# An attention kernel's gathers, long operations and copies set out anew by banks

## The chip, the cores and the metric

The kernel runs on the eight cores of one Trainium2 chip, a share of the samples on each, with no exchange between cores. The time is device microseconds of the slowest core. Cores 0 to 3 are die 0, cores 4 to 7 die 1.

## The reference

A recommendation model on 2048 samples, 256 on each core. A sample has 13 dense numbers and 26 indices into tables of 1250 rows of 64 (indices above are clamped), so F = 39 fields of E = 64. Three attention layers with 8 heads of 8 follow, then two multilayer nets and a sigmoid.

```python
def _interact(x, wq, wv, wr):
    q = einsum('bfe,oe->bfo', x, wq).reshape(b, f, H, d)
    v = einsum('bfe,oe->bfo', x, wv).reshape(b, f, H, d)
    attn = softmax(einsum('bihd,bjhd->bhij', q, q) / d ** 0.5)
    out = einsum('bhij,bjhd->bihd', attn, v).reshape(b, f, e)
    return relu(out + einsum('bfe,oe->bfo', x, wr))

all_input = concatenate([dense[:, :, None] * dense_embed, sparse_embed[arange(26), sparse]], axis=1)
att = all_input                      # b x 39 x 64
for i in range(3):
    att = _interact(att, att_wq[i], att_wv[i], att_wr[i])
return sigmoid(all_input @ lin_w.T + dnn(all_input) + att_dnn(att))   # 2496-1024-512-256-1 twice
```

## The kernel before

**Stages.** `attention_stage` is one block in which each engine runs its own program; `dense_stage` is a second block behind a barrier. The change is in the first, but for one constant of a wait in the second.

**Tiling.** A core's samples are in 11 chunks of 24 samples, the last of 18. A chunk in one layer is a *unit*: u = 0 to 32, unit u is chunk u % 11 of layer u // 11. A chunk is 8 groups of 3 samples (3 x 39 = 117 rows). The scores are worked on in *banks*, 172 in all: three parts of 4 heads, in one of four PSUM banks of `psS`. A unit has 5.33 banks (the last of a layer 4); `start(u)` is its first part, so it begins in bank `start(u)`/3.

**A bank.** PE makes the scores (L535), DVE the maximum of each row and head `m` (L642), DVE or POOL spreads it over a diagonal matrix `m_diag` (L332; POOL takes every odd bank, and all of them from `DIAG_ON_POOL` on), PE subtracts it by a matmul with `ones_block` (L544), ACT takes the exponential (L697), and PE multiplies by the values (L571), two banks behind. PE goes in steps of two banks.

**A unit.** Beside the banks of earlier units, a unit goes through these, each on its engine and at a bank that a function of u gives:

- in layer 1, POOL gathers rows of the tables (L236, `gather_one`), PE turns them (L278, `pe_turn`), ACT takes them into `x` (L299), DVE adds the dense fields.
- ACT makes the high half of x (`act_high`, L312), DVE the low half (`dve_low`, L318), PE projects (`pe_project`, L287), ACT copies the result to `qr` (L345) and writes the queries to DRAM (`write_q`); SP reads them back in two layouts, `q_bd` in three DMAs (L256) and `q_heads` in four (L260): `read_q`.
- PE makes the values (L293) and ACT spreads them in three operations (L353).
- when the unit's mixing is done (`mixed_at`), DVE turns the result (L359), takes reciprocals of the sums a bank later (L362), POOL normalises (`pool_norm`, L365), DVE turns it back into `o_back` (`dve_turn_back`, L371, two banks behind the reciprocals), SP copies that in six DMAs to `o_dense` (`move_o`, L271), DVE adds the residual (`dve_add`, L375), ACT takes the relu in two operations (L380), which is x of the next layer.
- in layer 1, SP copies x into `x_pair` (`w_ring` and `wide`) in four DMAs a chunk (`pair_chunk`) for the dense stage.

**What sets the order.** Every engine runs its program in order, and each waits on semaphores. `vector_heads` and `scalar_heads` put the long operations into the programs of DVE and ACT: in bank b, DVE first does what is in part 0 (reciprocals, turning back), then the bank's `m`, then the add (part 1). Waits that count below:

- `dve_turn_back(u)` waits for `normed` of its unit and for the landing of the six DMAs of `move_o(u-1)`, as both use `o_back`.
- `move_o(u)` waits for `turned_back` of unit u and `res_added` of unit u-1, as `o_dense` has one buffer.
- `read_q(j)` waits for the queries to be written and for the scores of unit j-2 to be done (`s_done` at `start(j-1)`/3, rounded up).

SP's program goes by units, in the order of its queue: `move_o(u-2)`, `read_q(u+2)`, `pair_chunk(u+2)`. Its DMAs are issued one behind the other. POOL issues 24 gathers (four chunks of six) ahead of bank 0, and the other 42 one a bank, in banks 0 to 41.

Of the kernel before, what the change touches and what calls it, by code (L numbers as in the profile page):

```python
# [17 lines left out]
I32 = mybir.dt.int32  # L18
ALU = mybir.AluOpType
# [4 lines left out]
P = 128  # L24
E = 64
# [10 lines left out]
TURN_SAMPLES = 4  # L36
TURNS_X = CHUNK // 2 // TURN_SAMPLES
GATHERS = 2 * TURNS_X
# [31 lines left out]
def build_kernel(nc, a, out):  # L70
    B = out.shape[0]
    ND, NS = a["embed"].shape[1], a["sparse"].shape[0] // TURN_SAMPLES
# [47 lines left out]
def attention_stage(nc, keep, sem, a, filled, ident, lin_w, w_ring, w0_in, x_pair, x_paired):  # L120
    ND, NS = a["embed"].shape[1], a["sparse"].shape[0] // TURN_SAMPLES
# [4 lines left out]
    T, TS = PACK * F, TURN_SAMPLES * NS  # L126
# [16 lines left out]
    EARLY, DIAG_ON_POOL = 24, 42  # L143
# [11 lines left out]
    with ExitStack() as ctx:  # L155
        sb = lambda name, shape, dt=F32: ctx.enter_context(nc.sbuf_tensor(name, shape, dt))
        psum = lambda name, shape: ctx.enter_context(nc.psum_tensor(name, shape, F32))

        idx_in = sb("idx_in", [TS, CHUNKS * GATHERS], I32)
        idx_f = sb("idx_f", [TS, CHUNKS * GATHERS])  # L160
        wrap = sb("wrap", [TS, CHUNKS * GATHERS])
        rows = sb("rows", [TS, CHUNKS * GATHERS], I32)
        base = sb("table_base", [TS, 1])
# [16 lines left out]
        xt = [sb(f"xt{s}", [TS, TURNS_X, 2, E]) for s in range(XT_RING)]  # L180
# [49 lines left out]
        def gather_one(pool, n):  # L230

            c, g, half = n // GATHERS, n % GATHERS // 2, n % 2
            if n % GATHERS == 0 and c >= XT_RING:
# [6 lines left out]
        def pair_chunk(sp, c):  # L240
            for half in range(2):
                copy_pair(sp, x_pair[half], x[c].rearrange("p g s f -> p (g s f)"), half, PACK * filled[c] // 2,
                          PACK * G4 * c, F, x_paired[c % 2])
# [54 lines left out]
        def act_take(act, u):  # L298
            nc.scalar.activation(x[u % X_RING].rearrange("p g s f -> p (g s) f")[:, :, ND:F],  # L299
                                 psP[:, B, 0:TURNS_X * TS].rearrange("p (n f) -> p n f", f=NS), ACT.Copy).then_inc(x_taken, 1)  # L300

# [100 lines left out]
        steps = -(-start(slots) // (2 * HALF)) * 2  # L402
        first = lambda u: layer(u) == 0

        def added(u):

            return u - LAG if 0 <= u - LAG < units else None
# [15 lines left out]
        def at(b, when):  # L423
            return next((u for u in range(first_slot, slots) if when(u) == b), None)
# [4 lines left out]
        for b in range(0, steps, 2):  # L429
# [3 lines left out]

        cut = mixed_at(units - 1) + 1
# [3 lines left out]
        def vector_heads(dve, b, part):  # L438

            u = at(b - 1, mixed_at)  # L440
            if part == 0 and u is not None and 0 <= u < units:
# [4 lines left out]
            u = at(b - 3, mixed_at)  # L446
            if part == 0 and u is not None and 0 <= u < units:
# [4 lines left out]
            u = at(b, add_at)  # L452
            k = None if u is None else added(u)
# [694 lines left out]
```

## Time and profile before

| | |
|---|---|
| three runs | 605.38, 605.56, 606.49 us, median 605.56 |
| profiled execution | 605.18 us, span of its slowest core (7) 602.9 us |
| spans of the cores | 580.8 to 602.9 us; die 0 median 583.9, die 1 600.9 |
| busy share on core 7 | PE 82%, PE's weight loads 72%, DVE 65%, ACT 59%, POOL 44% |
| attention stage | to 414 us, then the dense stage |

The page cuts the span into 40 slices of 15 us, a digit for the busy tenths:

```profile
PE   0228877768797999989999999994688998999996
DVE  4415587587575887858797777765968968444430
ACT  2225546565565687867887878764943449344443
POOL 5835776676554666666666666664000000000000
PEclk9998999998987999999999999997699999899999
```

The first two slices are the start (constants, first gathers, first projections), slices 4 to 13 are layer 1, 14 to 27 layers 2 and 3, the rest the dense stage, in which POOL has nothing. `PEclk` is the clock granted to TensorE in tenths of full speed.

### The profile page before, as it was taken

What the parts mean: (1) busy time and instruction counts of PE and PEld (TensorE: products, weight loads), DVE (VectorE), ACT (ScalarE), POOL (GpSimd) and SP (SyncE); (2) the same over time, 40 slices, a digit from 0 to 9 for tenths busy, and PEclk for the clock granted to TensorE, in tenths of its full rate; (3) what the DMA queues carried; (4) which work ended last, traced back from release to release, by engine and by line L of the source; (5) the groups of instructions that cost most, each with busy time, mean ns of one, the idle gap of its engine ahead of it and who ended that gap; (6) DMA issues with size and microseconds to landing.
All of it is one profiled execution on the core that took longest, in us unless ns stands there. A gap on an engine that the chain in (4) does not pass through costs nothing. (4 is left out here: it accounts for less than half of the span.)

```text
span 602.9 us, 16930 instructions; the slowest of 8 cores (580.8 to 602.9 us)
## 1 busy us (share of the span) xinstructions
PE 493.1 (82%) x6955; PEld 434.7 (72%) x6955; DVE 393.4 (65%) x536; ACT 355.9 (59%) x594; POOL 264.0 (44%) x254
## 2 busy tenths in 40 slices
PE   0228877768797999989999999994688998999996
PEld 0227766657576878777877888883687997799995
DVE  4415587587575887858797777765968968444430
ACT  2225546565565687867887878764943449344443
POOL 5835776676554666666666666664000000000000
PEclk9998999998987999999999999997699999899999
DMA  6415546556443445574444453530089688394000
GB/s 121 77 41 116 119 97 142 117 111 142 100 112 90 107 106 123 165 188 114 100 110 109 111 113 99 115 84 19 0 275 321 196 175 284 108 330 173 1 1 0
DMA packets 89839, 74.02 MB, mean 123 GB/s; under 512 B 63175, under 2 KB 80200, under 8 KB 87522
## 3 DMA queue, kind: packets, MB, share of 16 engines
q1 hardware_dynamic: 79682, 62.79, 40.5%
q10 hardware_dynamic: 7968, 8.39, 4.9%
q0 software_dynamic: 2112, 1.77, 1.9%
q8 instruction: 54, 0.88, 0.6%
q14 instruction: 23, 0.19, 0.1%
HBM read 47.91 MB, written 8.07 MB: 93 GB/s over the span
## 5 line engine op out<-in xcount | busy, mean ns | idle before, releaser
L332 POOL TENSOR_TENSOR m_diag<-m,minus_diag 117x468 fp32r<-117x468 f32 x151 | 161.4, 1078 | 129.4 <-DVE m L642 129.2
L535 PE MATMUL psS<-q_heads,q_bd 128*117 128x156 f32 x1032 | 177.3, 308 | 13.7 <-ACT e_sb L697 7.6
L535 PEld LDWEIGHTS psS<-q_heads,q_bd 128*117 128x117 f32 x1032 | 156.0, 186 | 23.6 <-ACT e_sb L697 10.8
L642 DVE TENSOR_REDUCE m<-psS 117x12 f32<-117x468 f32 x172 | 106.3, 624 | 64.2 <-PE psS L535 53.7
L960 PE MATMUL ps<-xT,w_part 128*128 128x256 f32 x960 | 125.5, 291 | 17.6 <-DVE w_part L887 15.4
L960 PEld LDWEIGHTS ps<-xT,w_part 128*128 128x128 f32 x960 | 120.0, 196 | 23.3 <-DVE w_part L887 16.3
L697 ACT ACTIVATE e_sb<-psS 117x468 f32<-117x468 f32 x172 | 91.5, 563 | 51.5 <-PE psS L544 28.4
L544 PE MATMUL psS<-m_diag,ones_block 117*117 117x468 f32 x172 | 83.7, 486 | 13.3 <-POOL m_diag L332 12.7
L236 POOL DMA_INDIRECT xt<-in_table,rows x66 | 69.9, 1060 | 20.0 <-issue 15.7
L353 ACT ACTIVATE v_sb<-psP,is_sample 117x512 f32<-117x512 f32 x99 | 60.8, 685 | 28.1 <-PE psP L293 19.4
L883 ACT ACTIVATE w_part<-w_ring 128x1280 fp32r<-128x1280 f32 x32 | 40.6, 1270 | 61.3 <-PE ps L960 54.1
L887 DVE TENSOR_TENSOR w_part<-w_ring,w_part 128x1280 fp32r<-128x1280 f32 x32 | 47.7, 1490 | 44.2 <-ACT w_part L883 44.0
L571 PEld LDWEIGHTS psO<-e_sb,v_sb 117*32 117x32 f32 x4128 | 48.5, 110 | 34.1 <-issue 31.6
L571 PE MATMUL psO<-e_sb,v_sb 117*32 117x39 f32 x4128 | 61.2, 203 | 10.6 <-issue 10.4
L318 DVE TENSOR_TENSOR x_part<-x,x_part 64x468 fp32r<-64x468 f32 x66 | 45.1, 684 | 34.5 <-ACT x_part L312 32.5
L287 PE MATMUL psP<-x_part,wqr_part 128*128 128x468 f32 x132 | 39.7, 426 | 28.9 <-DVE x_part L318 25.1
L345 ACT ACTIVATE qr<-psP 128x468 f32<-128x468 f32 x66 | 33.7, 563 | 32.7 <-PE psP L287 29.0
L375 DVE TENSOR_TENSOR o_dense<-o_dense,qr 64x936 f32<-64x936 f32 x33 | 49.7, 1506 | 2.4 <-DMA o_dense<-o_back 1.4
L287 PEld LDWEIGHTS psP<-x_part,wqr_part 128*128 128x128 f32 x132 | 24.2, 204 | 33.8 <-DVE x_part L318 26.1
L380 ACT ACTIVATE x<-o_dense 64x468 f32<-64x468 f32 x66 | 39.6, 600 | 14.7 <-DVE o_dense L375 14.2
L365 POOL TENSOR_TENSOR o_normed<-o_turned,recips 128x480 f32<-128x480 f32 x33 | 36.1, 1095 | 26.1 <-DVE recips L362 25.9
L544 PEld LDWEIGHTS psS<-m_diag,ones_block 117*117 117x117 f32 x172 | 31.6, 184 | 20.1 <-POOL m_diag L332 19.6
(61 smaller groups left out, 408.0 us busy)
## 6 DMA issues: line engine op xcount, KB each, us to landing
q_heads<-q_rows SPq DMA_DIRECT2D x132, 78.0 KB
w_ring<-in_dnn_w SPq DMA_DIRECT2D x8, 1280.0 KB, 12.4
w_ring<-in_att_w SPq DMA_DIRECT2D x8, 1280.0 KB, 14.6
q_rows<-qr ACTq DMA_DIRECT2D x66, 117.0 KB
q_bd<-q_rows SPq DMA_DIRECT2D x99, 78.0 KB
o_dense<-o_back SPq DMA_DIRECT2D x186, 39.0 KB
w_ring<-x SPq DMA_DIRECT2D x19, 117.0 KB
wide<-x SPq DMA_DIRECT2D x19, 117.0 KB
```

The lines of the kernel that those rows point to most:

```text
L236: nc.gpsimd.indirect_dma_start(out=xt[c % XT_RING][:, g, half, :], out_offset=None, in_=a["table"], in_offset=bass.IndirectOffsetOnAxis(ap ...
L287: last = nc.tensor.matmul(psP[:, half, 0:XN], wqr_part[:, part, layer * P:(layer + 1) * P], x_part[:, half, :], start=(part == HI), stop=( ...
L332: engine.tensor_tensor(m_diag[:, b % RING], m[:, b % RING, :].unsqueeze(2).to_broadcast([T, HEADS, F]), minus_diag[0:T, :].unsqueeze(1).to ...
L353: nc.scalar.activation(dst, src, ACT.Copy, scale=is_sample[0:T, k:k + 1]).then_inc(v_spread, 1)
L375: nc.vector.tensor_tensor(flat(mixed), o_dense[E:P].rearrange("p s x -> p (s x)"), flat(qr[u % QR_RING][E:P]), ALU.add).then_inc(res_added, 1)
L535: last = nc.tensor.matmul(psS[0:T, b % RING, j * HC:(j + 1) * HC], q_bd[u % Q_RING][:, hf, g].rearrange("p s f -> p (s f)"), q_heads[u % Q ...
L544: nc.tensor.matmul(psS[0:T, b % RING, 0:HALF * HC], ones_block[0:T, 0:T], m_diag[:, b % RING].rearrange("p h f -> p (h f)"), start=False, ...
L571: last = nc.tensor.matmul(psO[32 * q:32 * q + 32, hf, g * F:(g + 1) * F], v_sb[:, u % V_RING, g % G4 * 2 + g // G4, hf * QUADS + q, :], e_ ...
L642: nc.vector.tensor_reduce(m[:, b % RING, :], psS[0:T, b % RING, 0:HALF * HC].rearrange("p (h f) -> p h f", h=HEADS), AX_X, ALU.max).then_i ...
L697: nc.scalar.activation(e_sb[:, k % E_RING].rearrange("p h f -> p (h f)"), psS[0:T, k % RING, 0:HALF * HC], ACT.Exp, scale=SCALE) \
L887: nc.vector.tensor_tensor(w_part[:, i % 2, LO, 0:chunks(i)], raw_piece(i), w_part[:, i % 2, HI, 0:chunks(i)].bitcast(F32), ALU.subtract).t ...
L960: last = nc.tensor.matmul(ps[:, tile % 4, 0:B], w_part[0:k, i % 2, wp, c - j * KH, :], xT[0:k, xp, c, :], start=(c == 0 and m == 0), stop= ...
```

## The change

- **Gathers.** A chunk has 2 x 12 x 26 rows. They come in five gathers of up to 128 rows instead of six of 104: four full ones and one for the two rests of 56. PE turns them in two transposes of 128 columns and two matmuls with columns of the identity, instead of three transposes of 104. The host lays out indices and table bases accordingly (`by_gather`).
- **Their order.** Ten gathers at once, a wait of POOL for `x_turned` of two chunks, five more, then bank 0; the other 40 one a bank in banks 0 to 39. All diagonals are POOL's from bank 40 on instead of 42.
- **Places of the long operations.** `turn_at`, `values_at`, `spread_at`, `high_at`, `low_at`, `project_at`, `copy_at` get new banks. In layer 1 the values move to the turn's step (behind project and turn on PE), their spread two banks behind, projecting is always two banks behind the turn. On DVE `dve_turn_back` and `dve_add`, and on ACT `act_relu`, each go to the first bank that has none of the other long operations of that engine. The move's bank is one behind the later of `dve_turn_back(u)` and `dve_add(u-1)`, and the add's three or more behind the move.
- **SP's program** goes by banks: the move in its bank, and `read_q` of unit u+2 in the bank of `turn_at(u+1)`; in one bank the move of that bank comes before the read.
- **Pair copies** once for two chunks (24 DMAs instead of 44).

Cut to its core:

```diff
-TURN_SAMPLES = 4
-TURNS_X = CHUNK // 2 // TURN_SAMPLES
-GATHERS = 2 * TURNS_X
+GATHERS = 5
...
-    EARLY, DIAG_ON_POOL = 24, 42
+    EARLY, DIAG_ON_POOL = 3 * GATHERS, 40
...
             nc.gpsimd.indirect_dma_start(
-                out=xt[c % XT_RING][:, g, half, :], out_offset=None, in_=a["table"],
+                out=xt[c % XT_RING][:, n % GATHERS, :], out_offset=None, in_=a["table"],
...
-            for g in range(TURNS_X):
-                last = nc.tensor.transpose(psP[:, B, g * TS:(g + 1) * TS],
-                                           xt[c % XT_RING][:, g, :, :].rearrange("p b e -> p (b e)"),
-                                           ident[0:TS, 0:TS])
+            for g in range(FULL):
+                nc.tensor.transpose(psP[:, B, g * P:(g + 1) * P],
+                                    xt[c % XT_RING][:, 2 * g:2 * g + 2, :].rearrange("p b e -> p (b e)"), ident[:])
+            for half in range(2):
+                last = nc.tensor.matmul(psP[E * half:E * half + E, B, FULL * P:XR], xt[c % XT_RING][:, 2 * FULL, :],
+                                        ident[:, E * half:E * half + REST], start=True, stop=True)
...
-        values_at = lambda u: (start(u) + 2 if starting(u) else start(u + 1) - 6) // HALF // 2 * 2
-        turn_at = lambda u: (start(u) + 0) // HALF // 2 * 2
-        project_at = lambda u: (start(u) + (10 if starting(u) else 0)) // HALF // 2 * 2
-        split_at = lambda u: turn_at(u) + 1 if starting(u) else project_at(u) - (2 if u + 2 != CHUNKS else 1)
-        add_at = lambda u: -(-start(u) // HALF) + 1
+        turn_at = lambda u: start(u) // HALF // 2 * 2
+        values_at = lambda u: turn_at(u) if starting(u) else (start(u + 1) - 6) // HALF // 2 * 2
+        spread_at = lambda u: values_at(u) + (2 if starting(u) else 1)
+        high_at = lambda u: turn_at(u) + (1 if starting(u) else -4)
+        low_at = lambda u: high_at(u) + 1
+        project_at = lambda u: turn_at(u) + (2 if starting(u) else 0)
+        copy_at = lambda u: project_at(u) + 1
+        read_at = lambda u: turn_at(u + 1) if u >= 0 else project_at(u) + 3
         mixed_at = lambda u: -(-(start(u + 1) + 2 * HALF) // (2 * HALF)) * 2 + 1
+        def first_free(bank, taken):
+            while bank in taken:
+                bank += 1
+            taken.add(bank)
+            return bank
+        on_vector = {mixed_at(u) for u in range(units)} | {low_at(u) for u in range(-2, units - 2)}
+        on_scalar = {w(u) for w in (spread_at, high_at, copy_at) for u in range(-2, units - 2)}
+        back_bank = [first_free(mixed_at(u) + 3, on_vector) for u in range(units)]
+        for u in range(units):
+            move_bank.append(max(back_bank[u], add_bank[-1] if u else 0) + 1)
+            add_bank.append(first_free(move_bank[u] + 3, on_vector))
+            relu_bank.append(first_free(add_bank[u] + 1, on_scalar))
...
-                for u in range(first_slot, units):
-                    if u >= 2:
-                        move_o(sp, u - 2)
-                    j = u + 2
+                for b in range(read_at(first_slot), cut - 3):
+                    u = at(b, move_at, all_units)
+                    if u is not None and u < units - 2:
+                        move_o(sp, u)
+                    u = at(b, read_at)
+                    j = units if u is None else u + 2
                     if j < units:
                         sp.wait_ge(q_out[j % 2], Q_OUT * (j // 2 + 1))
...
                             sp.wait_ge(s_done, -(-start(j - Q_RING + 1) // HALF))
                         read_q(sp, j)
-                    if j < CHUNKS:
+                    if j < CHUNKS and (j % 2 == 1 or j == CHUNKS - 1):
                         sp.wait_ge(x_taken, j + 1)
                         sp.wait_ge(x_dense, j + 1)
-                        pair_chunk(sp, j)
+                        pair_chunks(sp, j - j % 2, j)
                     if u in (15, 16):
                         load_w0(sp, a, w_ring, w0_in, u - 15)
...
                 for n in range(EARLY):
+                    if n == 2 * GATHERS:
+                        pool.wait_ge(x_turned, 2)
                     gather_one(pool, n)
```

## Rows read from the trace of the kernel before

**Rows 1.** Waits of PE, core 7, 50 to 205 us: us, times, longest.
```profile
PE psO L571 <- issue: 10.4, 22, 1.2
PE psS L544 <- POOL m_diag L332: 7.8, 6, 2.8
PE psP L287 <- DVE x_part L318: 7.1, 4, 2.5
PE psS L535 <- DMA q_heads<-q_rows: 4.1, 2, 3.7
...
PE psP L278 <- DMA xt<-in_table,rows: 1.7, 2, 1.3
```

**Rows 2.** Waits of PE, core 7, 205 to 414 us.
```profile
PE psS L544 <- POOL m_diag L332: 4.8, 9, 0.7
```

**Rows 3.** Waits of DVE, core 7, whole span.
```profile
DVE o_back L371 <- DMA o_dense<-o_back: 6.4, 4, 3.1
```

**Rows 4.** Windows, core 7; columns in the first line.
```profile
core 7: us, PE busy (x) PEld busy (x) DVE busy (x) ACT busy (x) POOL busy (x), PEclk, DMA share, GB/s
50.00:205.00 155.00, 122.08 (x1956) 104.21 (x1956) 104.27 (x145) 91.98 (x169) 96.19 (x90) 0.94 0.51 114
205.00:414.00 209.00, 195.22 (x3704) 167.40 (x3703) 161.43 (x231) 157.88 (x289) 138.45 (x132) 1.00 0.47 115
190.90:196.50 5.60, 5.60 (x48) 4.80 (x48) 2.06 (x4) 2.78 (x5) 1.95 (x2) 0.50 0.18 51
```

**Rows 5.** Timeline, core 7: start, us, line, operation, [idle before <-releaser].
```profile
35.57 0.98 POOL L236 DMA_INDIRECT xt<-in_table,rows  x1 [0.27 <-issue]
...
38.25 0.44 ACT L299 ACTIVATE x<-psP 128x312 f32<-128x312 f32 x1 [7.37 <-remote]
```

**Rows 6.** Timeline, core 1, 4 to 50 us.
```profile
24.77 0.44 ACT L299 ACTIVATE x<-psP 128x312 f32<-128x312 f32 x1
...
36.89 0.98 POOL L332 TENSOR_TENSOR m_diag<-m,minus_diag 117x468 fp32r<-117x468 f32 x1
```

**Rows 7.** Timeline, core 7, 180 to 192 us.
```profile
180.11 4.82 SPq L271 DMA_DIRECT2D o_dense<-o_back  x6
...
185.03 1.97 SPq L256 DMA_DIRECT2D q_bd<-q_rows  x3
...
186.48 0.85 DVE L371 STREAM_TRANSPOSE o_back<-o_normed 128x640 f32<-128x640 f32 x1 [2.77 <-DMA o_dense<-o_back]
...
187.03 1.99 SPq L260 DMA_DIRECT2D q_heads<-q_rows  x4
...
190.89 1.39 PE L535 MATMUL psS<-q_heads,q_bd 128*117 128x156 f32 x4 [3.68 <-DMA q_heads<-q_rows]
```

**Rows 8.** Timeline, core 7, 233 to 239 us.
```profile
233.24 0.96 PE L535 MATMUL psS<-q_heads,q_bd 128*117 128x156 f32 x6
...
237.04 0.97 PE L535 MATMUL psS<-q_heads,q_bd 128*117 128x156 f32 x6
...
238.07 0.96 PE L535 MATMUL psS<-q_heads,q_bd 128*117 128x156 f32 x6
```

**Rows 9.** Timeline, core 1, 239 to 243 us.
```profile
239.17 0.85 DVE L371 STREAM_TRANSPOSE o_back<-o_normed 128x640 f32<-128x640 f32 x1 [2.45 <-DMA o_dense<-o_back]
239.94 0.61 DVE L642 TENSOR_REDUCE m<-psS 117x12 f32<-117x468 f32 x1
...
240.57 1.13 DVE L375 TENSOR_TENSOR o_dense<-o_dense,qr 64x936 f32<-64x936 f32 x1
...
240.62 2.84 POOL L332 TENSOR_TENSOR m_diag<-m,minus_diag 117x468 fp32r<-117x468 f32 x2 [2.86 <-DVE m L642]
...
242.59 0.47 PE L544 MATMUL psS<-m_diag,ones_block 117*117 117x468 f32 x1 [2.37 <-POOL m_diag L332]
```

**Rows 10.** Issues of the moves, core 7: duration ns min/median/max, first and last start us.
```profile
L271 SPq DMA_DIRECT2D o_dense<-o_back x186: 468/579/1747, 77.8 to 414.2; - x186
```

**Rows 11.** Gathers on POOL, from the page: busy, mean ns, idle before.
```profile
L236 POOL DMA_INDIRECT xt<-in_table,rows x66 | 69.9, 1060 | 20.0 <-issue 15.7
```

More of the change, by code:

```diff
@@ L124, in attention_stage @@
     K0 = F * E
-    T, TS = PACK * F, TURN_SAMPLES * NS
+    T = PACK * F
+    XR = CHUNK // 2 * NS
+    FULL = XR // P
+    REST = XR - FULL * P
+    assert GATHERS == 2 * FULL + 1 and REST <= E
     HF = GROUPS * F
@@ L179, in attention_stage @@
         v_sb = sb("v_sb", [T, V_RING, GROUPS, H, 32])
-        xt = [sb(f"xt{s}", [TS, TURNS_X, 2, E]) for s in range(XT_RING)]
+        xt = [sb(f"xt{s}", [P, GATHERS, E]) for s in range(XT_RING)]
         q_bd = [sb(f"q_bd{s}", [P, HALVES, GROUPS, PACK, F]) for s in range(Q_RING)]
@@ L420, in attention_stage, with at @@
+        assert all(add_at(u) < copy_at(u + QR_RING - 2) for u in range(units - QR_RING))
         first_slot = -2
         first_step = turn_at(first_slot)
-        def at(b, when):
-            return next((u for u in range(first_slot, slots) if when(u) == b), None)
+        def at(b, when, own=range(first_slot, slots)):
+            return next((u for u in own if when(u) == b), None)
+        all_units = range(units)
         edges = [start(u) for u in range(units + 1)]
         mixed_before = {b: 0 for b in range(first_step, 1, 2)}
-        for b in range(0, steps, 2):
+        for b in range(0, -(-start(slots) // (2 * HALF)) * 2, 2):
@@ L438, in vector_heads @@
         def vector_heads(dve, b, part):
-            u = at(b - 1, mixed_at)
-            if part == 0 and u is not None and 0 <= u < units:
+            u = at(b - 1, mixed_at, all_units)
+            if part == 0 and u is not None:
                 dve.wait_ge(o_copied, u + 1)
@@ L445, in vector_heads @@
                 dve_recip(dve)
-            u = at(b - 3, mixed_at)
-            if part == 0 and u is not None and 0 <= u < units:
+            u = at(b, back_at, all_units)
+            if part == 0 and u is not None:
                 dve.wait_ge(normed, u + 1)
@@ L460, in pool_heads @@
         def pool_heads(pool, b):
-            u = at(b - 1, mixed_at)
-            if u is not None and 0 <= u < units:
+            u = at(b - 1, mixed_at, all_units)
+            if u is not None:
                 pool.wait_ge(recip_done, u + 1)
@@ L468, in scalar_heads @@
         def scalar_heads(act, b):
-            u = at(b - 6, mixed_at)
-            if u is not None and units - 2 <= u < units:
+            u = at(b, move_at, all_units)
+            if u is not None and u >= units - 2:
                 move_o(act, u)
-            u = at(b - 1, add_at)
-            k = None if u is None else added(u)
+            k = at(b, relu_at, all_units)
             if k is not None:
@@ L576, in _ @@
                         last.then_inc(mix_done, len(due))
-                    u = at(b, values_at)
-                    if u is not None and 0 <= u + 1 < units:
-                        pe.wait_ge(qr_copied, 2 * min(u + (2 if starting(u) else 3), units))
-                        pe_values(pe, u + 1, layer(u + 1))
                     u = at(b, project_at)
@@ L601, in _ @@
                         pe_turn(pe, c)
+                    u = at(b, values_at)
+                    if u is not None and 0 <= u + 1 < units:
+                        pe.wait_ge(qr_copied, 2 * min(u + (2 if starting(u) else 3), units))
+                        pe_values(pe, u + 1, layer(u + 1))
             @block.vector
@@ L614, in _ @@
                 dve.wait_ge(idx_step, 4)
-                nc.vector.tensor_scalar(rows[:], wrap[:], base[:, 0:1], None, ALU.add).then_inc(idx_step, 1)
+                nc.vector.tensor_tensor(rows[:].rearrange("p (c g) -> p c g", g=GATHERS),
+                                        wrap[:].rearrange("p (c g) -> p c g", g=GATHERS),
+                                        base[:].unsqueeze(1).to_broadcast([P, CHUNKS, GATHERS]), ALU.add) \
+                  .then_inc(idx_step, 1)
                 def clear_queries(s):
@@ L836, in high_rows @@
                 for k in range(2):
-                    act.wait_ge(x_paired[k], PAIR * len(range(k, CHUNKS, 2)))
+                    act.wait_ge(x_paired[k], PAIR * len(range(k, -(-CHUNKS // 2), 2)))
             if n == 1 and part < Q:
@@ L1086, in _, with by_gather @@
                             low_piece(dve, n * SPLITS + PIECES + 2 + t)
+def by_gather(rows):
+    full = rows.shape[-1] // P
+    rest = rows.shape[-1] - full * P
+    out = np.zeros((P,) + rows.shape[1:-1] + (GATHERS,), dtype=rows.dtype)
+    for half in range(2):
+        for g in range(full):
+            out[..., 2 * g + half] = np.moveaxis(rows[half, ..., g * P:(g + 1) * P], -1, 0)
+        out[E * half:E * half + rest, ..., 2 * full] = np.moveaxis(rows[half, ..., full * P:], -1, 0)
+    return out
 def lay_out(inputs):
```

52 lines of the change are left out of this document (27 added, 25 removed).

## The prediction, written before the change was run

> **What bounds the kernel now.** I read first the page's slices and engine shares: only in the attention stage (to 414 us) does the change touch anything, and the two MLPs behind it keep their 189 us. Then the windows of the slowest core, 7. In layer 1 (50 to 205 us, 57 banks) PE is busy 122.08 of 155 us [rows 4]: 2.7 us a bank. In layers 2 and 3 (205 to 414) it is busy 195.22 of 209 us [rows 4]: 1.8 to 1.9 us a bank. So there a step of two banks takes 3.8 us (scores start at 233.24 and 237.04 [rows 8]) with almost no slack on PE: each stall put there goes into the end. In layer 1 there are 155 - 122 = 33 us of idle time, and the waits of PE name them: 10.4 us of "issue" between small matmuls, 7.8 for POOL's diagonals, 7.1 for `x_part`, 4.1 for queries that SP read late, 1.7 for gathered rows [rows 1]. Last the timelines around each wait. At the start core 7 takes its first gathered rows (L299) at 38.25 after 7.37 us of idle time marked "remote", while a POOL gather still runs at 35.57 [rows 5]; core 1 does the same at 24.77 [rows 6]. That is 13.5 us later, and the quickest core's span is 22 us shorter.
>
> **The waits that set the order.** PE needs DVE's maxima `m` of each bank. DVE runs in program order, and `turn_back(u+1)` (L371) stands ahead of the next `m` and waits until the six DMAs of `move_o(u)` have landed. `move_o(u)` needs `turn_back(u)` and `add(u-1)`, and it stands in SP's queue. Before, at least four banks lie between the last of these two and `turn_back(u+1)`; the wait still shows 4 times, 6.4 us in all [rows 3].
>
> **Part 1: moves, adds and reads by banks (the term that decides).** I wrote out both tables. After the change `add(u-1)` goes into the first free bank of DVE from `move(u-1)`+3, the move one bank behind it, and `turn_back(u+1)` keeps its bank. For u = 11, 14, 17, 21, 24, 27 this gives add(u-1), move, turn_back(u+1) in banks a, a+1, a+2: (72, 73, 74), (88, 89, 90), (104, 105, 106), (124, 125, 126), (140, 141, 142), (156, 157, 158). In the same bank a SP also has `read_q` for unit u+4, *ahead* of the move, and that waits for the scores of bank a+1 to be done (s_done = start(u+3)/3 rounded up; read 15 in bank 72 waits for 74 banks). From the start of the scores of bank a:
> - the scores of a+1 start at +1.03 (238.07 - 237.04) and are done at +2.0 [rows 8]; 0.1 to the read.
> - the read's seven DMAs occupy SP 4.0 us (185.03 to 189.02) [rows 7].
> - six moves at 0.579 and 0.03 between them: 3.65 us [rows 10]; 4.82 in a slow case [rows 7].
> - from the last issue to the end of DVE's wait 1.55 us (184.93 to 186.48) [rows 7]. Sum: +11.3.
> - `turn_back(u+1)` would be due at one step, 3.8, plus the scores of bank a+2, 0.97, plus its `m`, 0.61 [rows 8, 9]: +5.4.
>
> DVE therefore waits D = 5.9 us. Of that PE has some cover. When DVE waited 2.45 [rows 9], `m` ended at 240.55 and POOL began at 240.62; a diagonal alone takes 0.98 [rows 6], so PE could have gone on at 241.6. PE's work had ended 2.37 before 242.59, at 240.22: 1.4 us, which is D - 1.05. So 4.85 us a unit, **six times 29.1**. Outside that pattern, by the same working with their own banks: unit 9 (62, 63, 64; the read ahead needs the scores of 62 alone, so 1.03 less) 3.8, unit 20 (120, 121, 122; the read needs no later scores than those of 119) 1.75, unit 8 (56, 57, 58) 1.1: 6.7. In layer 1 a step is 5.4 us and hides more: unit 7 (53, 54, behind read 10 in 52) 3.85, unit 1 2.0, unit 6 1.1: 7.0. Move 14 stands behind the load of a weight tile: one issue more is 0.6 [rows 10], six slow moves more would be 4.8 [rows 7]; I take the middle, 2.5. Sum of part 1: **45.3**. The bounds: if the stalls land in time that PE spends waiting anyway (33 of 155 us in layer 1, next to none later) they cost 25; if the moves go at the slow row's 4.82, another 1.2 each for ten units, 57.
>
> POOL's two diagonals from 240.62 take 2.84 us [rows 9], where one takes 0.98 [rows 6], while DVE's add with two SBUF inputs runs (240.57, 1.13 us) [rows 9]. The Trainium skill, "SBUF — State Buffer", section "Who interferes with whom", says that such a pair on the port shared by GpSimd and DVE excludes each other for whole instructions; the row agrees (2.84 against 1.96), and it is why core 1's PE wait was 2.37 and not 1.4. After the change the add isn't right behind turn_back in the six units, so I leave that out; priced in by the rule it would be 6 x 5.8 = 34.9 instead of 29.1.
>
> **Part 2: what the same tables give back.** Reads stand ahead of moves and a unit earlier, so the 4.1 us for `q_heads` go [rows 1]: the late one (PE idle 3.68 to 190.89) came because six moves (180.11, 4.82) stood ahead of the read [rows 7]. What is late next is the move, counted above. One long operation a bank: the diagonals waited 7.8 us in pile-ups of DVE and POOL work; I take 4 of it and 2 of the 4.8 in layers 2 and 3 [rows 1, 2] (bounds 0 and 12.6). `low` right after `high`: only 1.7 of the 7.1 for `x_part`, since nine units of layer 1 keep `high`, `low` and `project` within three banks (bounds 0 and 7.1). Gather pauses: 55 issues for 66, of the 10.4 us of "issue" 1.5 (bounds 0 and 10.4) [rows 1, 11]. Sum 9.2, with q_heads **13.3**.
>
> **Part 3: gathers and the start.** A gather costs POOL 1.06 us for 104 rows [rows 11]. With 128 rows it costs between 1.06 and 1.06 x 128/104 = 1.30; so 58 to 72 us for 55, against 69.9. POOL is busy 96 of 155 us in layer 1 [rows 4]: either hides. The burst ahead of bank 0 falls from 24 gathers to 10 + 5, the five behind the wait for the second turn. If "remote" is what a burst does to the other engines of that die [rows 5], it mostly goes: 9 us of bank 0's delay on core 7 (of the 13.5 us by which the take is later, 7.37 of them one marked wait; bounds 0 and 13.5). The diagonal of bank 1 on core 1 ran at 36.89 behind gathers [rows 6]; POOL is free earlier and take and high now stand before the spread: 3 more (bounds 0 and 4: the diagonal was some four POOL instructions of 0.98 to 1.06 late). Against that chunk 3's last gather is issued in bank 4, and its turn is in step 4; chunks 4 and 6 have one bank. By the row for late gathered rows (1.3 at most, 1.7 for two [rows 1]) I charge 2 (bounds 0 and 5). Start and gathers: **10 gained**.
>
> **At nothing.** Two transposes and two small matmuls for three transposes: one instruction more in each of 11 turns, at 0.16 us as in the scores (0.97 for six [rows 8]) 2 us of PE if none hid, beside 33 us of idle time; they are in layer 1. Pair copies: 24 DMAs for 44, 20 x 0.579 = 11.6 us of SP's queue, which isn't the bound there; a copy of two chunks moves as many bytes. The `x_paired` wait of relu comes two chunks late but the relu is later too. The diagonal of bank 40 goes from DVE to POOL: 1 us on an engine with 59 us idle in that window [rows 4]. The values (PE, four matmuls) stay in the same step in layer 1, behind project and turn, or come one earlier, and their spread on ACT waits a bank longer: ACT is busy 92 of 155 us [rows 4], bounds -1 and 1. The index arithmetic works on 55 columns instead of 66. Relus and adds move later by 2 to 5 banks; the first dense pieces need only the last. The tail has two steps fewer and the same last bank: 0, bounds -1 and 1.
>
> **Clock.** On core 7 the idle stretch of 3.68 us before 190.89 is followed by 5.6 us at granted 0.50 [rows 4, 7], that is 1.2 GHz, though PE was busy all of it. At 2.4 GHz that work takes half: 2.8 us lost. The change makes seven stalls of 4.85 or 3.85 and one of 3.8. If none is followed by such a stretch, 0; if each of nine is, 25. I take **8**: three of them, since the traced fall is one among many shorter waits and later steps are denser.
>
> **Sum.** The profiled execution took 605.18 us, 2.3 more than its span 602.9; the median of the runs is 605.56, so no correction. 605.2 + 45.3 (part 1) - 13.3 (part 2) - 10 (part 3) + 8 (clock) = **635 us**. Its own range is 607 (stalls 25, clock 0) to 655 (stalls 57, clock 16).
>
> **The rivals.**
> - *A, the forecast, 0.58*: the move waits put DVE, then PE, to sleep some ten times. For: the order of SP's and DVE's queues leaves no other way, and rows 3, 7 and 9 show each link at work. Against: sizes rest on one step length.
> - *B, the other side, 0.26: the waits are absorbed and the gains stay.* The place is SP's queue at the six units. If the step at that place is long anyway (PE waiting for something else, as for 33 us in layer 1), `turn_back` is due later and D falls; below D = 1.05 PE feels nothing. That needs SP to be 4.9 us faster at each, so a read costing near nothing: then 605.2 - 23.3 = 582; with half of part 1 gone, no clock loss and the other 3.8 of the pile-ups given back too [rows 1], 605.2 + 22 - 23.3 - 3.8 = 600. So 582 to 600, the middle 591; against it, rows 7 show a read at 4.0 us.
> - *C, 0.14: the pause doesn't lift the start.* "Remote" may not come from the burst: core 1 has the same 24 gathers and no such stall [rows 6]. Then the 9 us stay, on top of A: 635 + 9 = 644.
> - *D, 0.02: no change*, within 0.2% (1.2 us; that is about what a measurement of this kernel can tell from no change).
>
> Range with 8 of 10: A's upper end holds C too, and most of B must be in, so 588 to 655. Faster 0.26, same 0.02, slower 0.72.
>
> **What would show it.** In the changed profile: the wait of `o_back` for DMA `o_dense` should be some 40 to 55 us in about ten places against 6.4 in 4; PE's wait for POOL's diagonals near 5 us at banks 74, 90, 106, 126, 142, 158; PE's waits for `q_heads` gone; granted clock near 0.5 behind some of these. On core 7 the take of chunk 0 near 25 to 30 us instead of 38, without "remote". Gathers x55 at 1.06 to 1.30. I am wrong in part 1 if `o_back` waits under 15 us, in part 3 if the first `exp` of die 1 still comes 7 us behind die 0, in part 2 if the waits of rows 1 stay.

## The result: 681.75 us, 12% slower, and the profile after

The changed kernel takes 681.75 us (median of four runs, 678.83 to 690.81); the kernel before, run beside it, 606.02. The ratio is 1.123, 95% interval 1.120 to 1.127; like all ratios here it leaves out runs in which the cores of one die were slowed at a lower clock (here the one at 690.81). The direction was forecast, the size was not: 635 us was the forecast and 655 the end of the range.

The profiled execution took 678.83 us, the span of its slowest core (5) is 677.0. Counting from the exponentials of banks 0, 57 and 171 in both traces, core 7 before against core 5 after:

| stretch | before | after | difference |
|---|---|---|---|
| to bank 0 | 50.8 | 36.7 | -14.1 |
| layer 1 (0 to 57) | 147.2 | 158.5 | +11.3 |
| layers 2, 3 (57 to 171) | 215.4 | 291.2 | +75.8 |
| behind | 189.5 | 190.6 | +1.1 |

The sum is 74.1, which is 677.0 - 602.9. These are the windows of the two long stretches, first before, then after (columns as in [rows 4]):

```profile
50.80:198.00 147.20, 115.68 (x1837) 98.51 (x1841) 97.38 (x137) 85.69 (x158) 90.46 (x85) 0.94 0.51 115
198.00:413.40 215.40, 201.09 (x3798) 172.69 (x3797) 168.32 (x239) 162.89 (x298) 142.99 (x137) 1.00 0.47 114
```

```profile
36.70:195.20 158.50, 121.83 (x1926) 101.34 (x1924) 93.55 (x139) 87.76 (x161) 91.06 (x87) 0.91 0.54 112
195.20:486.40 291.20, 224.20 (x3723) 188.22 (x3725) 167.53 (x238) 164.60 (x298) 149.31 (x135) 0.88 0.40 84
421.80:427.20 5.40, 5.34 (x50) 4.80 (x51) 3.75 (x6) 2.40 (x5) 2.73 (x3) 0.52 0.09 29
```

In layers 2 and 3 PE is idle 14.3 us before and 67.0 after: 52.7 of the 75.8. The other 23.1 are more busy time for what is nearly the same list of matmuls, at a mean granted clock of 0.88 instead of 1.00. The third row after is the stretch behind one stall (granted 0.52): PE is busy for 5.34 of 5.40 us, all but a little of it at the lower level of 1.2 GHz.

Waits of PE in layers 2 and 3, core 5 after (us, times, longest), which answer [rows 2]:

```profile
PE psS L565 <- POOL m_diag L337: 46.6, 12, 9.2
PE psS L556 <- ACT e_sb L724: 12.5, 27, 0.9
PE psS L556 <- DMA q_heads<-q_rows: 7.2, 5, 2.0
```

And of DVE, from 0 to 500 us, which answers [rows 3]:

```profile
DVE o_back L376 <- DMA o_dense<-o_back: 72.6, 13, 9.8
```

With one more of 2.6 us in the dense stage, which before has one too (3.1), the 6.4 us of waits in 4 places became 75.3 in 14. Below, D is such a wait of DVE for the landing of the moves, named by the unit that is moved. One of them, unit 11, core 5, bank by bank as the prediction had it:

```profile
227.84 1.05 PE L556 MATMUL psS<-q_heads,q_bd 128*117 128x156 f32 x6 [0.27 <-ACT e_sb L724]
...
228.97 1.91 SPq L259 DMA_DIRECT2D q_bd<-q_rows  x3
...
230.93 1.99 SPq L263 DMA_DIRECT2D q_heads<-q_rows  x4
...
233.01 4.28 SPq L274 DMA_DIRECT2D o_dense<-o_back  x6
...
238.73 0.84 DVE L376 STREAM_TRANSPOSE o_back<-o_normed 128x640 f32<-128x640 f32 x1 [6.48 <-DMA o_dense<-o_back]
239.50 0.61 DVE L666 TENSOR_REDUCE m<-psS 117x12 f32<-117x468 f32 x1
240.13 1.97 DVE L323 TENSOR_TENSOR x_part<-x,x_part 64x468 fp32r<-64x468 f32 x2
240.18 1.42 POOL L337 TENSOR_TENSOR m_diag<-m,minus_diag 117x468 fp32r<-117x468 f32 x1 [6.88 <-DVE m L666]
...
241.66 0.74 PE L565 MATMUL psS<-m_diag,ones_block 117*117 117x468 f32 x1 [5.58 <-POOL m_diag L337]
```

The scores of bank a+1 = 73 end at 228.89. The read begins 0.08 later and takes 3.95, the moves 4.28, the landing 1.44. DVE's turn_back was due at 238.73 - 6.48 = 232.25, that is 3.36 behind the scores (forecast 3.4). D is 6.48 (5.9), PE's stall D - 0.9 (D - 1.05). In each bank DVE makes the bank's `m` before it turns back, and not behind it as the order of parts given above has it; so the first diagonal that is late is that of bank 75, and PE's long stalls are at banks 75, 91, 107, 127, 143 and 159, one behind the banks named in the prediction. Its sum of times has the right order.

The start, core 5. The takes at 38.25 in [rows 5] and 24.77 in [rows 6] are those of chunk 1 and not, as the prediction has it, of the first gathered rows (chunk 0 is taken at 14.68 and 14.80). The take of chunk 1 is now at 21.50, without "remote", and the first exponential at 36.68. POOL's 4.26 us of idle time is the pause. These answer [rows 5].

```profile
21.50 0.44 ACT L304 ACTIVATE x<-psP 128x312 f32<-128x312 f32 x1 [1.19 <-PE psP L284]
...
21.73 0.94 POOL L238 DMA_INDIRECT xt<-in_table,rows  x1 [4.26 <-PE psP L284]
...
36.68 0.56 ACT L724 ACTIVATE e_sb<-psS 117x468 f32<-117x468 f32 x1 [0.34 <-issue]
```

### The profile page after: what moved, and what is told of

The parts are those of the page before. It is cut to its first block and busy times, and to the rows that moved or that the text cites. A ratio compares the mean times of both kernels' runs of the same rounds, so it can differ in the third digit from the quotient of the medians.

```text
span 677.0 us, 16960 instructions; the slowest of 8 cores (661.1 to 677.0 us)
## 1 busy us (share of the span) xinstructions
PE 524.3 (77%) x6988; PEld 454.5 (67%) x6988; DVE 387.8 (57%) x535; ACT 357.8 (53%) x594; POOL 260.8 (39%) x244
## 5 line engine op out<-in xcount | busy, mean ns | idle before, releaser
L556 PE MATMUL psS<-q_heads,q_bd 128*117 128x156 f32 x1032 | 185.3, 317 | 27.7 <-ACT e_sb L724 17.1
L556 PEld LDWEIGHTS psS<-q_heads,q_bd 128*117 128x117 f32 x1032 | 160.3, 193 | 46.3 <-ACT e_sb L724 29.7
L724 ACT ACTIVATE e_sb<-psS 117x468 f32<-117x468 f32 x172 | 95.0, 562 | 103.9 <-PE psS L565 84.3
L565 PE MATMUL psS<-m_diag,ones_block 117*117 117x468 f32 x172 | 87.5, 509 | 60.7 <-POOL m_diag L337 53.6
L592 PEld LDWEIGHTS psO<-e_sb,v_sb 117*32 117x32 f32 x4128 | 51.9, 117 | 34.5 <-issue 33.1
L914 DVE TENSOR_TENSOR w_part<-w_ring,w_part 128x1280 fp32r<-128x1280 f32 x32 | 47.7, 1490 | 45.5 <-ACT w_part L910 45.3
L592 PE MATMUL psO<-e_sb,v_sb 117*32 117x39 f32 x4128 | 65.2, 211 | 9.0 <-issue 8.7
L376 DVE STREAM_TRANSPOSE o_back<-o_normed 128x640 f32<-128x640 f32 x33 | 27.7, 840 | 75.6 <-DMA o_dense<-o_back 75.3
L238 POOL DMA_INDIRECT xt<-in_table,rows x55 | 56.1, 1020 | 21.2 <-issue 10.3
L370 POOL TENSOR_TENSOR o_normed<-o_turned,recips 128x480 f32<-128x480 f32 x33 | 46.2, 1400 | 23.5 <-DVE recips L367 22.5
L317 ACT ACTIVATE x_part<-x 64x468 fp32r<-64x468 f32 x66 | 38.9, 589 | 25.9 <-PE psP L292 24.7
L292 PE MATMUL psP<-x_part,wqr_part 128*128 128x468 f32 x132 | 40.4, 432 | 12.8 <-DVE x_part L323 11.3
```

Source lines behind the costliest of these rows:

```text
L238: nc.gpsimd.indirect_dma_start(out=xt[c % XT_RING][:, n % GATHERS, :], out_offset=None, in_=a["table"], in_offset=bass.IndirectOffsetOnAxi ...
L556: last = nc.tensor.matmul(psS[0:T, b % RING, j * HC:(j + 1) * HC], q_bd[u % Q_RING][:, hf, g].rearrange("p s f -> p (s f)"), q_heads[u % Q ...
L565: nc.tensor.matmul(psS[0:T, b % RING, 0:HALF * HC], ones_block[0:T, 0:T], m_diag[:, b % RING].rearrange("p h f -> p (h f)"), start=False, ...
L592: last = nc.tensor.matmul(psO[32 * q:32 * q + 32, hf, g * F:(g + 1) * F], v_sb[:, u % V_RING, g % G4 * 2 + g // G4, hf * QUADS + q, :], e_ ...
L724: nc.scalar.activation(e_sb[:, k % E_RING].rearrange("p h f -> p (h f)"), psS[0:T, k % RING, 0:HALF * HC], ACT.Exp, scale=SCALE) \
L914: nc.vector.tensor_tensor(w_part[:, i % 2, LO, 0:chunks(i)], raw_piece(i), w_part[:, i % 2, HI, 0:chunks(i)].bitcast(F32), ALU.subtract).t ...
```

## The experiments

The kernels ran on several chips, so each is compared with the kernel before on its own chip (605 to 609 us). Times of layers 2 and 3 are bank 57 to 171 on a core of the profiled execution.

### Gathers alone, and tables alone

`g_only`: the kernel before with the gather hunks. `s_only`: the changed kernel without them.

> The kernel before with the gathers of the change alone (five of up to 128 rows, ten at once, the pause, 15 ahead of bank 0, all diagonals on POOL from bank 40); every table of banks, SP's program and the pair copies stay as before. Theory 1 (the burst of 24 gathers holds up the other engines of die 1 at the start; the pause lifts it): bank 0 of die 1 at about 37 to 39 us instead of 44.7 to 50.8, nothing in layers 2 and 3, 590 to 596 us. Rival (the earlier bank 0 of the changed kernel comes from the tables, take and high ahead of the spread): bank 0 of die 1 stays near 47 us, 603 to 606 us.

> The changed kernel with the gathers of before (six of 104 rows, 24 at once, 42 late ones): only the tables, SP's program and the pair copies are new. Theory 1: the whole cost is here, and the gain of the start is gone, 686 to 694 us. Rival (the tables bring the start forward, the gathers do nothing): within 2 us of the changed kernel's 680.

604.41 us (ratio 0.994, 0.989 to 0.998) and 687.76 (1.130, 1.119 to 1.140). The whole loss comes without the gathers, from the tables, SP's program and the pair copies. `g_only` has bank 0 at 37.6 to 39.0 us on all cores, so the pause does lift the start; `s_only` has it at 42.5 to 48.5 on four cores (die 0 here, die 1 in the first traces: which die it is differs by chip); on its other four it is at 36.4 to 37.6, where the kernel before has 38.5 to 40.2 on its early die, so the tables bring some 2 us of the start. Yet `g_only` gains only 0.6%, 590 to 596 us was expected: on the die that starts late before, bank 0 to 60 takes 157 to 160 us in it, against 154 to 157 for that die in the first trace. Layers 2 and 3 take 217.2 to 219.6 us against 213.1 to 216.8. Part of the start is given back, most of it in layer 1. Why isn't settled.

### Gathers without the pause

`g_nopause`: as `g_only`, but 20 gathers ahead of bank 0 and no pause among them. Count and pause change together.

```diff
-    EARLY, DIAG_ON_POOL = 3 * GATHERS, 40
+    EARLY, DIAG_ON_POOL = 20, 40
-                    if n == 2 * GATHERS:
-                        pool.wait_ge(x_turned, 2)
```

> The kernel before with five gathers a chunk, 20 of them (four chunks) ahead of bank 0 without a pause, 35 late ones. Theory 1 (a burst of gathers holds up the other engines of one die): bank 0 on that die at 42 to 48 us, on the other at 38 to 40. Rival (the fewer, larger gathers do it, or POOL being free for bank 0's diagonal): both dies at 37 to 40 us, as with the pause.

The profiled execution took 604.58 us; a ratio isn't resolved, and what counts here is the start. Bank 0 is at 38.7 to 39.6 us on die 0, 43.7 to 51.3 on die 1. On core 7 of it (timeline):

```profile
29.53 0.94 POOL L238 DMA_INDIRECT xt<-in_table,rows  x1 [0.27 <-issue]
...
36.90 1.84 ACT L357 ACTIVATE v_sb<-psP,is_sample 117x512 f32<-117x512 f32 x3 [16.98 <-remote]
...
38.62 0.44 ACT L303 ACTIVATE x<-psP 128x312 f32<-128x312 f32 x1
```

17 us of "remote" are there with a burst of 20; no kernel with the pause has bank 0 later than 39.0 us. Cores 4 and 6 have such waits too (7.5 and 14.0 us); core 5 has none and still starts at 47.6. What happens inside the wait no row shows, and whether the pause or the smaller number lifts it isn't separated.

### Reads behind the moves

`read_late`: `read_at` two banks later, all else as changed.

```diff
-        read_at = lambda u: turn_at(u + 1) if u >= 0 else project_at(u) + 3
+        read_at = lambda u: turn_at(u + 1) + 2 if u >= 0 else project_at(u) + 3
```

> The changed kernel with each read of queries (units 2 and up) two banks later in SP's program, so that move(u) stands ahead of read(u+4) in all six of the tight units; DVE's, ACT's and PE's programs are untouched. Theory 1 (D of 6 to 7.5 us is the read's wait for scores plus its seven issues ahead of the move): at units 11, 14, 17, 21, 24, 27 D falls by 4 to 5 us to 2 to 3, PE's stall to 1 to 2, granted clock in layers 2 and 3 back above 0.95; 625 to 640 us. Rival (the add in DVE's queue one bank ahead is what makes the move late, the read only fills time that passes anyway): D falls by under 1.5 us, time above 665. Second rival (reads now too late for the scores): waits of PE for q_heads take the place, 650 to 670.

645.8 us (1.062, 1.052 to 1.071): 36 us less than the changed kernel, somewhat above what was expected. The first rival (D falls by under 1.5 us) falls. D on core 1 is 4.29, 0.38, 2.85, 0.03, 5.22 and 0.03 for units 11, 14, 17, 21, 24, 27, from 6.48, 9.85, 6.60, 7.15, 7.48, 5.71 on core 5 of the changed kernel. The second rival holds in part: PE's waits for `q_heads` in layers 2 and 3 are 14.2 us in 9 places. The reads two banks later are late themselves.

### The same order in the kernel before

`swap_before`: one block of SP's program moved, nothing else.

```diff
-                    if u >= 2:
-                        move_o(sp, u - 2)
                     j = u + 2
...
                         read_q(sp, j)
+                    if u >= 2:
+                        move_o(sp, u - 2)
```

> The kernel before with one thing changed: in SP's program read_q(u+2) stands ahead of move_o(u-2). All banks and all other programs are as before. Theory 1 (the read's wait for scores in front of the move is the core of D): by the banks the read waits for the scores of bank 73 and turn_back(12) is in 74, and so in one unit of three, the others have one or two banks more: D about 6.5, 5 and 2, 11 us a period of 16 banks on PE, and clock; 690 to 750 us, with turn_back waiting over 100 us in all. Rival (only the later add of the changed tables makes the wait): under 620 us.

757.2 us (1.248, 1.240 to 1.255), just above the range. DVE, core 7, 40 to 570 us (turning back waits 103.4 us over the whole span):

```profile
DVE o_back L371 <- DMA o_dense<-o_back: 99.6, 18, 6.8
...
DVE o_dense L375 <- DMA o_dense<-o_back: 37.1, 5, 10.8
```

The old banks of DVE don't help once a read that waits for scores stands ahead of a move. The rival falls.

### The add one bank nearer

`add_gap2`: one number.

```diff
-            add_bank.append(first_free(move_bank[u] + 3, on_vector))
+            add_bank.append(first_free(move_bank[u] + 2, on_vector))
```

> The changed kernel with add_at two banks or more behind the move instead of three. By the tables move and turn_back then stand in banks 71 and 74, 87 and 90, 103 and 106, 139 and 142, 155 and 158 for units 11, 14, 17, 24, 27, but still 125 and 126 for unit 21. Theory 1: the stalls of the five go (D under 1 us), the one of unit 21 stays at 6 to 7 us; PE's long waits for m_diag in layers 2 and 3 fall from seven to about two, clock mostly back; 618 to 635 us. Rival (the stalls come from something that all six share but not from the distance of the gate to turn_back, as the landing of the moves or the reads): all stay, above 665.

635.15 us (1.043, 1.036 to 1.051), at the end of the range. Units 11, 14, 17, 24 and 27 have D of 0.03 us. Unit 21, which the tables leave tight, keeps it (core 3):

```profile
346.89 3.63 SPq L274 DMA_DIRECT2D o_dense<-o_back  x6
...
351.96 0.84 DVE L376 STREAM_TRANSPOSE o_back<-o_normed 128x640 f32<-128x640 f32 x1 [6.83 <-DMA o_dense<-o_back]
...
354.89 0.74 PE L565 MATMUL psS<-m_diag,ones_block 117*117 117x468 f32 x1 [5.91 <-POOL m_diag L337]
```

A stall is where the tables put it. But layers 2 and 3 still take 236.8 us, 21 more than before, and only some 6 are that stall; another 4.0 is at bank 95, where DVE waits in the add for a move (more on that below). So there had to be a second cause.

### Both, and the old back half

`both`: `add_gap2` with reads one bank later (in one bank the move comes first). `old_heads`: the changed kernel with `turn_back`, move, add and relu in their old banks and SP's old program.

> The changed kernel with the add two banks or more behind the move, and every read of queries (units 2 and up) one bank later, so that in the tight units the move stands ahead of the read in the same bank. Theory 1: unit 21's D falls from 6.8 to 2 to 3 us, units 1, 4 and 7 of layer 1 (9.4, 6.6, 6.0 with add_gap2) to 1 to 4, layer 1 takes 150 to 156 us and not 165; 608 to 622 us. Rival (layer 1's long waits come from the pair copies of two chunks that stand between the read and the move): unit 1 keeps over 6 us, layer 1 over 160, 625 to 635.

> The changed kernel with the old banks for turn_back, move, add and relu and SP's old program by units (move u-2, read u+2, pair copies of two chunks); gathers, values, spread, high, low, project and copy stay as changed. Theory 1 (the cost is in the order of move, add, turn_back and read alone): no wait of turn_back over 3 us, layers 2 and 3 215 to 219 us, granted clock 1.00 there, 596 to 606 us, about as the gathers alone. Rival (the new places of the front operations cost by themselves, in ACT's and PE's waits): layers 2 and 3 take over 225 us, 612 to 630.

619.47 us (1.019, 1.012 to 1.026) and 618.16 (1.016, 1.007 to 1.025). In `both` layer 1 takes 150.1 us and no D is above 4 (unit 21 keeps 3.5, for 2 to 3 expected). But the pair copies follow the read in SP's program, so they went behind the move with it: `both` doesn't tell the read from the copies. In the changed kernel the four copies take 3.0 of the 8.6 us between the start of the read and that of the move of unit 1. `old_heads` has turn_back waiting 8.0 us in all, near the 6.4 of [rows 3], and yet needs 227.1 to 238.6 us in layers 2 and 3. Here the rival was right: a new place in the front half costs by itself. The waits of ACT name it, core 7 of `old_heads`, layers 2 and 3. The kernel before has 21.7 us of the first row and 3.6 of the second, and nothing of the third:

```profile
ACT e_sb L720 <- PE psS L561: 22.7, 23, 2.0
ACT x L385 <- DVE o_dense L380: 12.9, 9, 2.3
ACT x_part L317 <- PE psP L292: 12.3, 7, 2.9
```

`act_high(u+2)` writes `x_part`, of which there is one, and so waits until PE has projected unit u+1. Four banks ahead of the turn instead of two, it comes before that. ACT waits, its exponentials queue behind, PE's scores wait for them (`e_sb` 11.8 us in 24 places against 5.6 in 8 before), and queries are written later (`q_heads` 6.8). The changed kernel's trace has the same row, 14.5 us in 7.

### High two banks ahead of the turn, as before

One number, on three kernels:

```diff
-        high_at = lambda u: turn_at(u) + (1 if starting(u) else -4)
+        high_at = lambda u: turn_at(u) + (1 if starting(u) else -2)
```

> old_heads with one number changed: high_at two banks ahead of the turn in layers 2 and 3, as before, and not four. Theory 1 (at four banks ahead ACT reaches act_high while PE hasn't yet projected the unit before from the same x_part, waits, and its exponentials and then PE's scores wait behind it: the trace of old_heads has 12.3 us of ACT waiting for psP L292 at L317 in layers 2 and 3 and the kernel before none): that wait goes, PE's waits for e_sb fall from 12 to 5 us, for q_heads from up to 7 to under 2, layers 2 and 3 take 215 to 219 us instead of 227 to 239; 596 to 604 us, at or below the gathers alone. Rival (another of the front's new places, the values or the spread, costs it): layers 2 and 3 over 225 us, over 610.

> The changed kernel with the same one number changed. It acts twice: ACT's wait at act_high goes (some 7 to 10 us), and the low halves leave DVE's banks to the adds: by the tables move and turn_back now are one bank apart only for units 11 and 21 in layers 2 and 3 (three banks or more for 14, 17, 20, 24, 27). Theory 1: two long stalls left there (5 to 7 us each, at banks 75 and 127), layers 2 and 3 232 to 242 us instead of 279 to 291, layer 1 as it was; 622 to 634 us. Rival (the stalls go with the read's place and not with the distance of the move from turn_back): over 650.

> The kernel with the add at two banks, the reads one bank later and high at two banks ahead: by the tables no unit of layers 2 and 3 has its move nearer than three banks to turn_back. Theory 1: turn_back waits under 5 us in all there, PE's waits for e_sb near 5, clock 0.99 or more; the add still waits for its move in places (26.9 us of DVE in all in 'both', most of it beside other work), layers 2 and 3 218 to 226 us, layer 1 148 to 152; 603 to 612 us. Rival (adds two banks behind the move cost as much as they save): layers 2 and 3 stay at 231 to 234.

`old_heads_high2` 599.39 us (0.990, 0.985 to 0.994), `after_high2` 631.3 (1.041, 1.036 to 1.047), `both_high2` 599.86 (0.990, 0.986 to 0.994). The row "ACT x_part <- PE psP" is gone, and layers 2 and 3 take 216.9 to 222.1 (all cores), 235.0 and 221.1 us. `both_high2` came out 3 us better than expected, the other two within their ranges. In `old_heads_high2` PE waits 5.9 us for `e_sb` and 0.3 for `q_heads` there, from 11.8 and 6.8. In `after_high2` the long stalls left there are at banks 75 and 127, 5.6 and 4.9 us, as the tables say (and smaller ones, 3.8 at bank 65 and 3.4 at bank 91). So this one number (which places `low` too) did two things: it made ACT wait, and, since `low` follows `high`, it took DVE's banks from the adds and pushed them to where the moves came too late.

PE's waits in layers 2 and 3 in `both_high2`, core 4, 190 to 402 us, are about those of the kernel before (5.4, 5.6 and 1.8 us on core 7):

```profile
PE psS L565 <- POOL m_diag L337: 8.2, 9, 3.1
PE psS L556 <- ACT e_sb L724: 5.4, 13, 0.7
PE psS L556 <- DMA q_heads<-q_rows: 1.1, 2, 0.7
```

Turning back waits for no move there any more. With the add two banks behind its move DVE waits for the landing in the add instead, 22.5 us in 11 places in layers 2 and 3, at most 3.8 at a time. Of that little reaches PE, but for 3.1 us at bank 95: SP had issued a weight tile right ahead of that move, and the landing was 4.6 us behind the last issue (6.1 in `gap2_high2`, where PE loses 5.0).

### The last corner: reads early again

`gap2_high2`: `both_high2` with `read_at` as changed.

> both_high2 with the reads of queries back in their changed bank, ahead of the moves (the add at two banks and high at two banks ahead stay). By the tables no unit of layers 2 and 3 is tight, but in layer 1 units 1, 4 and 7 still have the read, for unit 1 the pair copies too, ahead of a move one or two banks before turn_back. Theory 1: layers 2 and 3 as in both_high2, 217 to 222 us; in layer 1 turn_back waits 15 to 22 us in three places as with add_gap2, PE 12 to 18 us of it, layer 1 158 to 166 us; 608 to 616 us. Rival (where the tables leave room, the place of the read in SP's queue is of no account, and reads in time are worth the 8 us of q_heads that both_high2 waits in layer 1): 592 to 600 us.

614.39 us (1.011, 1.006 to 1.015). Layers 2 and 3 220.2 us, so where no move is tight the read's place is free, but layer 1 155.1 against 143.7 (`both_high2`). Turning back waits in two places of layer 1, 12.9 us, and not in three, 15 to 22; the rival falls. Unit 1, core 2, has read, pair copies and then the move:

```profile
89.95 2.50 SPq L263 DMA_DIRECT2D q_heads<-q_rows  x4
...
92.55 0.54 SPq L113 DMA_DIRECT2D w_ring<-x  x1
...
94.42 1.12 SPq L115 DMA_DIRECT2D wide<-x  x1
...
95.63 10.65 SPq L274 DMA_DIRECT2D o_dense<-o_back  x8
...
101.89 0.84 DVE L376 STREAM_TRANSPOSE o_back<-o_normed 128x640 f32<-128x640 f32 x1 [8.60 <-DMA o_dense<-o_back]
```

The combinations in one table:

| kernel | us | ratio | layers 2, 3 | PE idle there | PE busy |
|---|---|---|---|---|---|
| before | 606.0 | 1 | 215.4 | 14.3 | 201.1 |
| changed | 681.8 | 1.123 | 291.2 | 67.0 | 224.2 |
| reads later (two banks) | 645.8 | 1.062 | 260.6 | 41.3 | 219.3 |
| high -2 | 631.3 | 1.041 | 235.0 | 26.3 | 208.7 |
| add 2 | 635.2 | 1.043 | 236.8 | 29.6 | 207.2 |
| add 2, reads later (one) | 619.5 | 1.019 | 233.3 | 24.4 | 208.9 |
| add 2, high -2 | 614.4 | 1.011 | 220.2 | 15.6 | 204.6 |
| add 2, high -2, reads later (one) | 599.9 | 0.990 | 221.1 | 16.0 | 205.1 |
| old back half | 618.2 | 1.016 | 238.6 | 26.7 | 211.9 |
| old back half, high -2 | 599.4 | 0.990 | 218.6 | 15.1 | 203.6 |

Two of them beat the kernel before by 1%. They keep the change's gathers and early start, and some 3 to 6 us of its loss in layers 2 and 3, whose cause no run isolates. Their intervals overlap that of the gathers alone (0.994), so no run shows that the rest of the tables gains anything.

## Why the prediction was right in its direction and too small

Of the spans' 74.1 us the forecast has 30.0. The 44.1 that it lacks are 21.3 of busy time, nearly all of it at the lower clock (29.3 more where the clock was to bring 8), 12.0 in part 1 (stalls of 57.3 for 45.3) and 11.8 in part 2 with the gathers' charge of 2 (0.5 more idle time for 11.3 less); the start gave 2.1 more than forecast, the dense stage took 1.1.

- **Part 1, the mechanism: right, and shown.** The six units forecast stall. `swap_before` makes the stalls, `add_gap2` removes five and leaves the one named.
- **Part 1, the size: too small.** The six stalls of PE are 5.58, 9.25, 5.7, 6.1, 6.6 and 4.8 us, 38.0 in all, against 29.1 and 2.5 for the load. Four of the six moves took 4.3 to 4.8 us and not 3.65. In unit 14 DVE went on 5.65 us behind the last issue, with the weight tile issued just ahead of the move, in the other five 1.43 to 1.64; no run leaves the load out. Units 8, 9 and 20 cost PE 6.1 us for 6.7. In unit 11 the due time and the cover were right to 0.2 us. Of layer 1 the forecast was wrong: units 1, 4 and 6 have D of 9.35, 5.15 and 5.16, with 6.9, 2.6 and 3.6 us of it on PE, where 2.0, 0 and 1.1 stood. Unit 4 isn't in the forecast, though its move (38) is one bank ahead of turning back (39). For unit 1 it left out the four pair copies between read and move (3.0 us from 89.76 to 92.74), which it had put "at nothing"; read and moves were slower there too (5.4 and 5.1 us for 4.0 and 3.65). Unit 7 had D 0.7 instead of 4.9. Sum of layer 1: 13.1 for 7.0.
- **Part 2: a step that failed in its mechanism.** It gave back 13.3 us; net, nothing came back. Moving `high` and `low` was booked there as a small gain, and its wait for the earlier projection was put at nothing without a look at `x_part`. PE's waits rose by 7 us for `e_sb` and 5 for `q_heads` in layers 2 and 3 (12.5 and 7.2 after; 5.6 and 1.8 before, in the view of [rows 2]); in `after_high2` they are 4.1 and 1.2. Through DVE's banks the same move made most of the stalls too, which part 1 had counted from the finished tables: with it undone alone, 681.8 goes to 631.3. The gains forecast for layer 1 did come: its `q_heads` waits went, those for `x_part` fell from 7.1 to 6.1, "issue" from 10.4 to 8.7, and of 13.9 us for diagonals 13.1 are stalls of part 1, so the pile-ups (7.8) nearly went.
- **Clock: the term that was off most, 8 forecast, 23 measured** in layers 2 and 3 (busy 224.2 against 201.1), and 6.1 more in layer 1, of which 2.7 are the turns (6.3 us for 3.6). I took three low stretches. One followed every long stall: behind unit 9's and each of the six the granted clock was 0.50 to 0.52 for 4 to 6 us. The upper bound of the forecast, 25, was near the truth (by its own list of eight stalls it is 22), but its range took 16.
- **Part 3: right in mechanism, small by 2.** Bank 0 came 14.1 us earlier, 12 were forecast; a gather of 128 rows took 1.02 us in the mean, not more than the 1.06 of one of 104. The charge of 2 us for late rows didn't fall due (1.6 us of waits in layer 1, 1.7 before).
- **Diagonals beside a DVE operation with two SBUF inputs.** The prediction left this out of the sum because the add is not right behind turning back. In unit 11 `dve_low`, which has two such inputs as well, comes right behind the next `m`: it takes 1.97 us for two (1.30 alone), POOL's diagonal beside it 1.42 (0.97 alone). The Trainium skill, "SBUF — State Buffer", section "Who interferes with whom", calls the port pair that the two share an exclusive lock. The trace agrees in direction: one behind the other they would need 2.27 us, and both were done 1.97 us after the first began. The stall is D - 0.9 and not the D - 0.1 priced for this.
- **Rivals.** B (absorbed) and D fell: layers 2 and 3 have nothing that absorbs. C fell: with the pause the start is lifted. But its gain was partly lost in layer 1 in `g_only`, which no rival had.

## What to carry to other kernels

When long operations are dealt to free slots of an engine, follow each moved one through every single buffer it writes and through the slots it takes from others: here an operation moved two banks earlier gained nothing that a run shows, made its own engine wait, and took the slots that kept another engine's copies in time. In an in-order DMA queue, put nothing that waits for later work ahead of a copy that an engine on the path waits for; where it must be, leave its issues, the copy's and the landing as distance (9.8 us from the scores on in unit 11, an estimate of five banks). And count a stall of PE with what the clock adds: here 23 us on 53.

## What the runs showed of the hardware that was not expected

- Behind PE stalls of 5 to 9 us the granted clock fell to its lower level: 0.52 over 5.4 us behind a stall of 6.58, with PE busy for 5.34 of them. Scores that take 0.97 took 1.77 at 425.06. Over layers 2 and 3 the extra busy time was 23 us for 53 of extra idle time, 33 for 75 in `swap_before`, 8 for 12 in `after_high2`; 2 to 4 in the three kernels of 614 us and less. Shorter waits can cost it too: `old_heads` has none above 2.8 us there, and core 7 still has 11 us more busy time for 12 of idle (core 0: 3 for 9).
- Ten gathers, a pause of 4 us and five more leave both dies alike at the start (35 to 39 us to bank 0 in every such kernel). Twenty without a pause cost the cores of one die 5 to 12 us more, on three of the four in waits that the trace marks "remote". Which die is late differs from chip to chip.
- A gather of 128 rows occupies POOL no longer than one of 104 (means of a core 0.99 to 1.07 us against 1.05 to 1.09, shortest 0.94 against 0.98).
